# A two-step graph kernel: VectorE's slots in line instead of in an engine loop

**Trace summary.** How to read it: one execution, slowest core, us unless ns; L and a number is a source line. 1 busy time by engine, 2 the same in 40 slices (tenths; PEclk the granted TensorE clock), 3 DMA queues, 4 the chain that set the end, 5 groups by cost and what they waited for, 6 DMA issues and landing times.

```text
span 2741.5 us, 31624 instructions
## 1 busy us (share of the span) xinstructions
PE 2132.9 (78%) x8490; PEld 1462.2 (53%) x8490; DVE 2091.7 (76%) x5870; ACT 1235.8 (45%) x1632; POOL 119.7 (4%) x171
## 2 busy tenths in 40 slices
PE   2759985888898989145867999595989999899655
PEld 1547764666676777033425556263565566466344
DVE  1488787787887878842488888888898888888883
ACT  3435542455444545014334655352555654654331
POOL 1010000000000000000000000000000000000001
PEclk9979997999999999568988999797999999999877
DMA  5344443344444441003220211111112111211100
GB/s 130 109 109 104 94 96 93 81 106 104 96 103 97 115 114 50 10 2 113 78 66 1 70 38 45 49 34 44 38 35 66 38 45 56 64 30 45 38 16 20
DMA packets 94434, 181.00 MB, mean 66 GB/s; under 512 B 8832, under 2 KB 54336, under 8 KB 94272
## 3 DMA queue, kind: packets, MB, share of 16 engines
q1 hardware_dynamic: 86784, 135.07, 16.5%
q0 software_dynamic: 7488, 44.31, 8.4%
HBM read 158.89 MB, written 20.45 MB: 65 GB/s over the span
## 4 chain that ended last, share of the span: by engine, by line
DVE 38%; PE 33%; issue 12%; ACT 9%; DVEq 5%; DMA 2%; SPq 0%; ACTq 0%; POOL 0%; POOLq 0%
PE ax L452 17%; DVE e L1138 7%; DVE w L843 5%; PE tr L432 4%; DVE w L987 4%; DVE found L991 4%; PE sg L525 3%; ACT e L603 2%; PE lg L462 2%; DVEq L755 2%; DVE e L1148 2%; DVE negmax L797 2%; PE op L497 2%; ACT junk L648 2%; ACT e L630 2%
## 5 line engine op out<-in xcount | busy, mean ns | idle before, releaser
L525 PE MATMUL sg<-feat,slab 128*128 128x257 f32 (+1 forms) x2704 | 895.4, 489 | 46.8 <-DMA slab<-in_adjt 46.8
L525 PEld LDWEIGHTS sg<-feat,slab 128*128 128x128 f32 x2704 | 508.3, 190 | 423.6 <-issue 318.7
L648 ACT ACTIVATE junk<-e,minus_t 128x3327 bf16<-128x3327 f32 x144 | 442.2, 3071 | 263.5 <-DVE minus_t L836 224.2
L583 ACT ACTIVATE pt<-tr 128x512 f32<-128x512 f32 (+1 forms) x442 | 239.1, 558 | 695.7 <-PE tr L432 693.2
L432 PE MATMUL tr<-ident,e 128*128 128x128 f32 x1352 | 211.3, 285 | 283.9 <-DVEq L1156 170.5
L452 PE MATMUL ax<-xa,pt 128*128 128x256 f32 x1352 | 343.0, 401 | 97.8 <-ACT pt L583 97.8
L432 PEld LDWEIGHTS tr<-ident,e 128*128 128x128 f32 x1352 | 175.2, 148 | 326.3 <-DVEq L1156 126.5
L452 PE MATMUL ax<-feat,pt 128*128 128x256 f32 x1352 | 329.1, 388 | 6.5 <-ACT pt L583 6.5
L452 PEld LDWEIGHTS ax<-xa,pt 128*128 128x128 f32 x1352 | 259.7, 202 | 136.5 <-ACT pt L583 64.4
L843 DVE SCALAR_TENSOR_TENSOR w<-e,tx 128x3327 f32<-128x3327 f32 x84 | 309.6, 3686 | 9.1 <-issue 2.3
L452 PEld LDWEIGHTS ax<-feat,pt 128*128 128x128 f32 x1352 | 249.7, 194 | 42.9 <-ACT pt L583 8.7
(11 more groups left out here) (251 smaller groups left out, 1804.7 us busy)
## 6 DMA issues: line engine op xcount, KB each, us to landing
slab<-in_adjt SPq DMA_DIRECT2D x104, 448.0 KB, 3.4
xa<-in_adjt POOLq DMA_DIRECT2D x52, 832.0 KB, 8.9
slab<-in_adjt SPq DMA_DIRECT2D x104, 384.0 KB, 3.2
part_dram<-part SPq DMA_DIRECT2D x26, 256.0 KB, 4.0
part<-part_dram SPq DMA_DIRECT2D x26, 256.0 KB, 3.9
xa<-in_x SPq DMA_DIRECT2D x1, 3328.0 KB, 15.3
qh<-q_hi SPq DMA_DIRECT2D x52, 64.0 KB, 2.4
ql<-q_lo SPq DMA_DIRECT2D x52, 64.0 KB, 2.5
```

What stands on the lines that cost most here:

```text
L525: last = pe.matmul(dst, slab[p % 2][:, b, :], rhs, start=j == 0, stop=j == NT - 1)
L583: act.activation(pt[i][:, 0:blocks * P], tr[i][:, 0:blocks * P], ACT.Copy).then_inc(tr_copied, 1)
L648: act.activation(junk[:, 0:N], es[a][:, 0:N], fn, bias=minus_t[:, a:a + 1], accum_out=into[:, a:a + 1]).then_inc(probed, 1)
```

**Timings so far.**

- time, median of 3 runs: 2743.35 us (2741.74 to 2744.4)
- the profiled execution, time: 2743.15 us
- the profiled execution, span: 2741.5 us
- TensorE (PE) busy: 2132.9 us, 78%
- VectorE (DVE) busy: 2091.7 us, 76%
- ScalarE (ACT) busy: 1235.8 us, 45%
- GpSimd (POOL) busy: 119.7 us, 4%
- chain that ended last: DVE 38%, PE 33%, issue 12%, ACT 9%, DVEq 5%
- instruction queues: 1.02 MB and 0.61 MB in 162 packets

**Computes.**

```python
S = adj + I
Rf = S / S.sum(axis=1)[:, None]
Rb = S / S.sum(axis=0)[:, None]
Xf = Xb = Xa = h;  Z = 0
for s in range(2):
    logits = (Xa @ W1) @ W2 @ (Xa @ W3).T
    # per row: keep the largest logits until their softmax mass passes 0.9,
    # then a softmax over the kept ones
    A = nucleus_softmax(logits, 0.9)
    Xf, Xb, Xa = Rf @ Xf, Rb @ Xb, A @ Xa
    Z = Z + Xf @ U1[s] + Xb @ U2[s] + Xa @ U3[s]
out = x + layernorm(h + Z) * gamma + beta
```

**Modification.** VectorE gets a function of its own that calls every slot with a Python number; the loop on the engine is no longer there, and per step the program of VectorE holds eight slots in line where the loop held two. The other engines keep their loops.

```diff
+        def slots_in_line(step_fn):
+
+            step_fn(-1, 1, False, False, True)
+            for g in range(GROUPS):
+                step_fn(g, g % 2, g > 0, True, g < GROUPS - 1)
+            step_fn(GROUPS, GROUPS % 2, True, False, False)
+
         def slots(step_fn, eng):
 
             step_fn(-1, 1, False, False, True)
...
-                slots(slot, dve)
+                slots_in_line(slot)
```

**Effect.** The edit hardly moved the run time (-0.49%).

The kernel with VectorE's slots in line took 2731.3 us (median of 5 runs, 2730.33 to 2731.82); beside it the kernel before took 2744.4 us (2741.74 to 2747.31). The ratio is 0.9951 with a 95% interval of 0.9936 to 0.9965: it is faster, by about 13 us. All lines behind the new function stand seven further down: L1095 is now L1102, L772 is L779, L797 is L804, L783 is L790, L826 is L833.

A forecast was written before the change was run, and what follows sets the result against it. No engine idles long: PE and VectorE are each busy about three quarters of the span, handing work over twice per pair. Gains of 2 us in step 0, 4 in step 1 and 1 for registers give 2736 us, range 2720 to 2752.

The forecast's parts named there:

- The total and its direction: Whole kernel: 7 us off, about 2736 us; chances 0.48 faster by over 0.2%, 0.28 within 0.2%, 0.24 slower.
- The jumps of step 0 will mostly be waited for elsewhere: Step 0, first instruction of a pair: jumps cost about 9 us, mostly waited at L797 for logits instead; 2 us counted.
- 4 us in step 1 and 1 us for registers: Step 1, L783: jumps' share 5 us, partly taken back at L826, so 4 us gained; register arithmetic gains 1 us.
- The skip over the While body costs 3.0 us on average in the loop and 3.0 in line, so I leave it unchanged: VectorE before L1095, on the path to PE's next pair: 63.3 us in 26 pairs, counted as no change.
- a risk on the slow side only, with all 16 becoming long: Skips before L1095: all 16 from the loops cost 5.1 us, adding 34 us, less the 7, about 2770 us.

**Why the prediction was right, and where it was not.**

**The main cause.** The kernel became faster because the branch over the While body, which VectorE takes once per pair before it zeroes the entries below the threshold, came to stand at better places in the program. In the loop one of the two slots had its branch at a place where the code behind it arrives late, and every round met it again: about 4.7 us in four pairs of step 0 and 3.6 us in three of step 1, where the others take 1.3. In line each slot has a place of its own, and 5 of 26 are long. In every long one a packet of instructions is fetched while VectorE waits, in no short one. The sum of these waits fell from 63.3 to 48.8 us, of which 4.5 us came back as two waits for code a few instructions further on, and the span fell by 13.0. With the loop kept and 96 empty instructions put ahead of it, the sum fell to 35.3 us and the kernel took 0.9893 of the time of before, less than the in-line kernel's 0.9951. Doing away with the loop was not what helped; what made the other 3 of the 13 us was not separated.

**The total and its direction** (7 us off, about 2736, more likely faster): 2731.3 us is inside the range of 2720 to 2752, and it did get faster. But the sum was made of the wrong terms: the item that brought about 10 of the 13 us was put at nothing, so that the total came out near was luck.

**"The jumps of step 0 will mostly be waited for elsewhere"**: right. In the eight pairs that were the loop, the first instruction of a pair lost about 10 us less, and the wait for ScalarE's logits that follows grew by 10.1 us, from 14.7 to 24.8. PE had been released before the jump. The kernel with the loop kept and 96 empty instructions ahead shows it again: there the first instruction of three pairs lost 5.3 to 5.5 us behind the jump, and by the ratios it is about 0.6% faster than the in-line one.

**"4 us in step 1 and 1 us for registers"**: not settled. The kernel with the loop kept and no long skip, and an in-line kernel moved by empty instructions so that one long skip is left, took 2717.05 and 2718.63 us. In step 1 alone the profiles of these two differ by 4.3 us in favour of the in-line one, near the 4 that were counted, but in step 0 it needs 6.4 us more, of which 5.5 are waits for code at or right behind a skip. Without such waits some 2 to 3.5 us would be left for jumps and registers in the whole kernel, an estimate, less than the 3.5 to 4.3 us by which the runs of either kernel spread.

**"The skip over the While body costs 3.0 us on average in the loop and 3.0 in line, so I leave it unchanged"**: this is the step that failed. The unchanged item fell by 14.5 us. Both means were right as read, but each was a mean of two kinds: the eight in the loop were four of about 4.7 us and four of about 1.3, and the three in line were 2.67, 1.32 and 5.16 us. Three cases in line were no sample for 16 new ones, of which three turned out long. The prediction did say that this item lay on the path and that the new code would place every skip elsewhere; it took this as a risk on the slow side only, with all 16 becoming long, and had not asked what share of places is long at all: 22 of 128, going by the bounds that the runs show, about one in six. Four in eight and three in eight in the loops were bad luck, and any move was likely to improve on it. At one in six, the 16 skips that left the loops would have about 3 long ones in place of 7; with some 3 us each that is 12 us less, an estimate from these rows; it was 11.3 us over these 16 and 14.5 over all 26.

**Pairs in which the body ran** were not told apart in the prediction. It would have mattered little for the sum, but it is why, in the in-line kernel with 96 empty instructions ahead, two skips that were expected to be long stayed short (1.52 and 1.42 us).

**What to carry to other kernels.**

A wait that the profile puts down to issue, behind a branch, and that alternates between two values from slot to slot can be a matter of where the code stands: look at the single values, not at their mean, and for instruction packets within the long ones, before an unrolling is given credit for removing it. A loop freezes such a place for all its rounds, for better or worse; empty instructions in a stretch where the engine waits anyway move it, and here 96 of them brought 1.1% with the loop kept, twice what unrolling brought. When the loop's own jump is judged, ask which engine had been released before it: time in front of a later wait for another engine is not a gain.

**What the hardware showed that was not expected.**

- The wait behind a taken branch over 143 instructions has two values: 1.3 to 1.7 us with the reading of the flag, or 2.6 to 5.2 us, with a period of 128 instructions (8192 bytes) in the place of the branch. It was long at places 48 to 69 in 25 of 25 cases where the body had not run. The wait is for code: an instruction packet of 8192 bytes starts within each of the 25, and within none of the other 131 skips, and VectorE goes on 1.8 to 2.3 us after the packet's start. That the bad stretch is about 20 places wide fits a jump 16 instructions longer than a block of 128, with an edge at about place 64; this is worked out from the traces, and no run varied the length of the jump.
- Time saved at this branch comes back about whole: 28.0 us less idle time went with a span 30.0 us shorter, 18.1 with 20.5, 14.5 with 13.0 and 11.6 with 14.1. Each figure is from one profiled execution of either kernel, and the runs of the kernel before alone spread from 2739.54 to 2751.6 us, so the differences between the pairs mean little.
- 96 drains at the start and up to 34 in the middle of the program, in stretches where VectorE waits for a transfer or for ScalarE, cost little: with 96 drains pair 0 of step 0 began at 132.0 and 132.8 us in two kernels with the loop, against 132.4 in the kernel before; in line it began at 133.0 us with 96 and 132.8 with 40, against 131.5 without.
